# A graph layer's edge pass with another order within a pair: x added behind both normalisations, both one-hot transposes ahead of both edge products

## Chip, cores and metric

One core of one Trainium2 chip. The metric is the device time of one execution in microseconds; it is the median of three runs.

## The reference, cut to what matters

```python
h = jnp.maximum(_layernorm(x, axis=-1), 0.0)          # x: 6250 x 256
xf = layernorm(h @ ntm_w.T + ntm_b, norm_g, norm_b)   # 6250 x 128
edge_attr = rbf @ rtm_w.T + rtm_b                     # rbf: 106250 x 32
i, j = (edge_index[0], edge_index[1])                 # 106250 edges, sorted by j (dst)
cat = jnp.concatenate((xf[i], xf[j], edge_attr), axis=-1)
h = layernorm(cat @ l1_w.T + l1_b, ln_g, ln_b)
m = jax.nn.gelu(h, approximate=False) @ l2_w.T + l2_b
agg = jax.ops.segment_sum(m, j, num_segments=x.shape[0])
return x + agg @ mtn_w.T
```

All values are float32.

## The kernel before

A node phase makes two tables of 128 features per node, `p_table` (the source's share of `cat @ l1_w.T`) and `q_table` (the destination's). The edge pass then takes the 106,250 edges in 104 groups of 1,024, two groups (h = 0 and 1) to a pair, 52 pairs. Of each group GpSimd gathers the source rows, 128 a time, from `p_table`; SyncE loads the edge attributes and a window of 80 rows of `q_table`; VectorE compares destinations with the window to a one-hot matrix, TensorE transposes it (as bf16), ScalarE copies it into `edge_t`, and one product of `edge_t` with `win_q` gives the destination's and the attribute's share. VectorE adds the gathered rows, takes the reciprocal root of the variances that ScalarE summed, and normalises; ScalarE applies GELU; TensorE sums by window with the one-hot matrix (`sums`) and applies `l2` (`messages`). Eight groups ("virtual", one in 13) aren't gathered from the table: their p rows are computed from gathered rows of x in small parts (`part`, at two places of a pair) that share a PSUM bank with the result product. With a lag of three pairs, each pair also makes the 121 output rows of one unit: ScalarE copies them from `acc`, TensorE multiplies (`result_unit`), VectorE adds x (`add_x_unit`). Engines work in the order of their own programs and meet at semaphores, so the order within `pair` of each engine decides what waits.

Of the kernel before, what the change touches and what calls it, by code (L numbers as in the profile page):

```python
# [94 lines left out]
def bass_gnn_layer(nc, x, src, dst, rbf_t, ntm_w, ntm_b, rtm_w, rtm_b, norm_g, norm_b,  # L95
                   l1_w, l1_b, ln_g, ln_b, l2_w, l2_b, mtn_w, out):
    with ExitStack() as ctx:
# [215 lines left out]
        def later(n, least):  # L313

            return not isinstance(n, int) or n >= least
# [43 lines left out]
        def add_x_unit(dve, u, slot, again):  # L359

            dve.wait_ge(res_ready[again], u + 1)
            dve.wait_ge(x_u_in[again][slot], slot_turn(u, slot))

            if slot < 2 and later(u, 2):
                dve.wait_ge(o_out[again][slot], slot_loaded(u, slot) - 16)
            n = rows_of(u)
            nc.vector.tensor_tensor(out_u[0:n, slot, :], res_ps[0:n, :], x_u[0:n, slot, :], ALU.add)\  # L367
              .then_inc(fin_ready[again], 1)
# [105 lines left out]
        def pass_vector(dve, results=False):  # L474
# [11 lines left out]
            def window_start(g):  # L486
                return dve.value_load(base[0:1, bass.ds(g, 1)], min_val=0, max_val=NODES)
# [10 lines left out]
            def count_diagonal(g, h, slot):  # L498

                dve.wait_ge(oht_copied, g + 1)  # L500

                if later(g, 2):
                    dve.wait_ge(msg_ready, g - 1)
                nc.vector.tensor_scalar(diag[:, h, :], ident[0:WIN, 0:WIN], counts[:, slot:slot + 1], None, ALU.mult)\
                  .then_inc(diag_ready, 1)

            def add_sums(g, h):
                add_messages(g, h, window_start(g))
# [60 lines left out]
            def normalise(p, par, h, beside_rstd):  # L569


                n = 0
                dve.wait_ge(nt_step, NT_STEPS * (2 * p + h + 1))
                for a in range(2):
                    for t in range(a * HALF, (a + 1) * HALF):
                        if beside_rstd:
                            rstd_step(p, par, h + 1, n)
                            n += 1
                        ins = nc.vector.scalar_tensor_tensor(  # L579
                            z[:, par, h, t, :], z[:, par, h, t, :], nt[:, 1, 2 * h * GT + t:2 * h * GT + t + 1],  # L580
                            lng_ps, ALU.mult, ALU.mult)
                    ins.then_inc(norm_step, 1)
                    if beside_rstd:
                        rstd_step(p, par, h + 1, n)
                        n += 1
                    dve.wait_ge(norm_step, 4 * p + (2 * h + a + 1))
                    t = slice(a * HALF, (a + 1) * HALF)
                    nc.vector.tensor_tensor(  # L588
                        z[:, par, h, t, :], z[:, par, h, t, :],
                        lnb_ps.unsqueeze(1).to_broadcast([P, HALF, FEAT]),  # L590
                        ALU.add).then_inc(z_ready, 1)
                if beside_rstd:
                    for n in range(n, NT_STEPS):
                        rstd_step(p, par, h + 1, n)
# [32 lines left out]
            def pair(p, par, first, warm, last):  # L627
                if last:

                    for h in range(2):  # L630
                        add_gathered(p, par, h, warm)
                        if h == 1:
                            for before in range(2):
                                add_sums(2 * p - 2 + before, before)
                            for now in range(2):
                                count_diagonal(2 * p + now, now, 2 * par + now)
                        for n in range(NT_STEPS):
                            rstd_step(p, par, h, n)
                        normalise(p, par, h, False)
                    if results:  # L640
                        add_x_unit(dve, p - UNIT_LAG, 1 - par, 0)
                    return
                starts = []
                for h in range(2):
                    add_gathered(p, par, h, warm)
                    one_hot(2 * p + 2 + h, (2 * par + h + 2) % 4, not first)

                    if not first:
                        starts.append(window_start(2 * p - 2 + h))

                for n in range(NT_STEPS):
                    rstd_step(p, par, 0, n)
                    if not first and n >= NT_STEPS - 4:
                        h, part = divmod(n - (NT_STEPS - 4), 2)
                        if part:
                            add_messages(2 * p - 2 + h, h, starts[h])
                for h in range(2):
                    count_diagonal(2 * p + h, h, 2 * par + h)
                if results and p % 6 == 0 and p // 6 < len(VIRTUAL):
                    keep_root(p)  # L660
                normalise(p, par, 0, True)
                if results and later(p, UNIT_LAG):
                    add_x_unit(dve, p - UNIT_LAG, 1 - par, 0)
                normalise(p, par, 1, False)
                if results and p % 6 >= 2 and p // 6 + 1 < len(VIRTUAL):
                    stats(p // 6 + 1, range(2 * (p % 6 - 2), 2 * (p % 6 - 1)))

# [130 lines left out]
        def pass_tensor(pe, results=False):  # L798
# [44 lines left out]
            def part(p, place):  # L843
                if (p, place) not in PLACES:
                    return
                work, i = PLACES[p, place]

                if p >= UNIT_LAG:
                    pe.wait_ge(fin_ready[0], p - UNIT_LAG + place)
                if work == "T":  # L850
                    pe.wait_ge(v_relu, i + 1)
                    if i > 0:
                        pe.wait_ge(v_copied, 2 * i)
                    for half in range(2):
                        for t in range(2):
                            ins = nc.tensor.transpose(v_ps[:, (2 * half + t) * P:(2 * half + t + 1) * P],
                                                      h_v[:, t, half * P:(half + 1) * P], ident[:, :])
                    ins.then_inc(v_turned, 1)
                elif work == "Y":
                    pe.wait_ge(v_ht, i + 1)  # L860
                    for half in range(2):
                        ins = nc.tensor.matmul(v_ps[:, 0:2 * P], ntm_t[:, half, :], ht_v[:, half, :],  # L862
                                               start=(half == 0), stop=(half == 1))
                    ins.then_inc(v_y, 1)
                else:
                    pe.wait_ge(v_yc, 2 * i + 2)
                    for t in range(2):
                        nc.tensor.matmul(v_ps[:, t * FEAT:(t + 1) * FEAT], yc_v[:, t * P:(t + 1) * P],
                                         ab_t[:, 0:FEAT], start=True, stop=True)
                    for t in range(2):  # L870
                        ins = nc.tensor.matmul(v_ps[:, 2 * FEAT + t:2 * FEAT + t + 1], ysq_v[:, t * P:(t + 1) * P],
                                               ones[:, 0:1], start=True, stop=True)
                    ins.then_inc(v_p, 1)
# [10 lines left out]

            def pair(p, par, first, warm, last):
                for h in range(2):
                    if results and h == 1:
                        part(p, 0)
                    if not last:
                        transposes(2 * p + 2 + h, (2 * par + h + 2) % 4)  # L890
                    if h == 0 and not first:
                        for before in range(2):
                            messages(2 * p - 2 + before, before)
                    if not last:
                        product(2 * p + 2 + h, h, True)
                if results and not last and later(p, UNIT_LAG):
                    parts_read(p)
                    result_unit(pe, p - UNIT_LAG, 1 - par, 0)
                for h in range(2):
                    sums(2 * p + h, h, 2 * par + h, not first)  # L900
                    if results and h == 0:
                        part(p, 1)
                    if results and last and h == 0:
                        result_unit(pe, p - UNIT_LAG, 1 - par, 0)
# [648 lines left out]
```

## Time and profile before

| | us |
|---|---|
| median of 3 runs | 1103.42 (1101.87 to 1104.19) |
| profiled execution, its own time | 1101.52 |
| its span in the profile | 1099.7 |
| busy: PE / PEld | 863.3 (79%) / 788.3 (72%) |
| busy: DVE | 888.5 (81%) |
| busy: ACT | 652.1 (59%) |
| busy: POOL | 789.0 (72%) |

The mean granted TensorE clock was 0.803 of full speed. PE is the TensorE matmul, PEld its weight load, DVE is VectorE, ACT ScalarE, POOL GpSimd. Busy time is instructions' own time; the gap between two gathers on POOL is not counted as busy. The chain of work that ended last is made up of:

```profile
PE 39%; DVE 28%; issue 12%; POOL 10%; ACT 8%; DVEq 1%; DMA 1%; ACTq 0%; SPq 0%; POOLq 0%
```

### The profile page before, as it was taken

The page shows a single profiled execution, that of the slowest core. Times are in us where ns is not written, and L with a number is a line of the kernel's source. Part 1 is how long each engine was busy: PE and PEld are TensorE (multiplying, and loading weights), DVE is VectorE, ACT ScalarE, POOL GpSimd, SP SyncE. Part 2 cuts the span into 40 slices and gives each one's busy share as a digit, 9 for nine tenths or more (in the row PEclk, how much of TensorE's full clock was granted, in tenths as well). Part 3 has the DMA queues.
Part 4 walks back from the last instruction along what each step waited for, and adds up shares of the span by engine and source line. Part 5 has one row for each costly group of instructions (what it writes and reads, how often), then busy time and mean ns, then how long its engine had stood idle before and what let it go on. Part 6 is the DMA issues. An engine that isn't in the chain of part 4 may idle for free.

```text
span 1099.7 us, 21505 instructions
## 1 busy us (share of the span) xinstructions
PE 863.3 (79%) x5667; PEld 788.3 (72%) x5667; DVE 888.5 (81%) x3356; ACT 652.1 (59%) x2616; POOL 789.0 (72%) x845
## 2 busy tenths in 40 slices
PE   5995677878877787888878887888788878888764
PEld 3784576767767777777777776777677777777763
DVE  7876578788888888978797879787888878788884
ACT  3883555656566665666565656565566556666652
POOL 7774777777777777777777777777777776777720
PEclk9997778787888877787878778877878787888875
DMA  9974222232322323232323232232323232323220
GB/s 246 282 231 128 70 77 81 75 88 84 88 84 82 91 82 91 81 91 79 92 76 97 76 88 84 84 88 81 90 81 91 82 91 71 97 78 95 83 55 20
DMA packets 85546, 105.36 MB, mean 96 GB/s; under 512 B 27045, under 2 KB 67641, under 8 KB 85417
## 3 DMA queue, kind: packets, MB, share of 16 engines
q0 software_dynamic: 27616, 58.71, 18.8%
q1 hardware_dynamic: 56696, 45.01, 14.2%
q8 instruction: 49, 0.80, 0.3%
q14 instruction: 81, 0.66, 0.2%
q10 hardware_dynamic: 1104, 0.18, 0.1%
HBM read 90.95 MB, written 12.88 MB: 94 GB/s over the span
## 4 chain that ended last, share of the span: by engine, by line
PE 39%; DVE 28%; issue 12%; POOL 10%; ACT 8%; DVEq 1%; DMA 1%; ACTq 0%; SPq 0%; POOLq 0%
PE pre_ps L818 19%; DVE z L579 10%; POOL gath L463 10%; DVE z L588 5%; ACT gel L708 4%; PE agg_ps L839 4%; PE agg_ps L840 3%; DVE z L533 3%; PE agg_ps L1091 2%; PE oht_ps L356 2%; PE pre_ps L1118 2%; ACT edge_t L687 2%; DVE out_u L367 2%; DVE onehot L480 2%; PE oht_ps L862 1%
## 5 line engine op out<-in xcount | busy, mean ns | idle before, releaser
L463 POOL DMA_INDIRECT gath<-p_table,src_all x767 | 724.1, 944 | 246.0 <-issue 228.6
L818 PE MATMUL pre_ps<-win_q,edge_t 128*128 128x128 f32 x1664 | 286.7, 344 | 70.5 <-ACT edge_t L687 68.6
L818 PEld LDWEIGHTS pre_ps<-win_q,edge_t 128*128 128x128 f32 x1664 | 270.3, 254 | 79.2 <-ACT edge_t L687 79.2
L831 PE MATMUL agg_ps<-onehot,gel 128*128 128x80 f32 x1664 | 236.5, 294 | 73.8 <-ACT gel L719 68.1
L831 PEld LDWEIGHTS agg_ps<-onehot,gel 128*128 128x128 f32 x1664 | 220.8, 207 | 97.8 <-issue 49.9
L708 ACT ACTIVATE gel<-z 128x128 f32<-128x128 f32 x832 | 244.3, 298 | 31.0 <-DVE z L533 26.2
L719 ACT ACTIVATE gel<-z 128x512 f32<-128x512 f32 x208 | 126.9, 626 | 224.6 <-DVE z L588 217.7
L579 DVE SCALAR_TENSOR_TENSOR z<-z,nt,agg_ps 128x128 f32<-128x128 f32 x832 | 255.2, 341 | 0.2
L533 DVE TENSOR_TENSOR z<-pre_ps,gath 128x512 f32<-128x512 f32 x192 | 123.5, 680 | 43.7 <-DMA gath<-p_table,src_all 41.0
L708 ACT ACTIVATION_READ_ACCUMULATOR gel<-z 128x1 f32 x832 | 158.7, 191 | 0.0
L588 DVE TENSOR_TENSOR z<-z,agg_ps 128x512 f32<-128x512 f32 x208 | 142.8, 687 | 3.6
L687 ACT ACTIVATE edge_t<-oht_ps 80x1024 f32<-80x1024 bf16 x104 | 105.3, 1013 | 19.5 <-PE oht_ps L806 18.9
L806 PE MATMUL oht_ps<-ident_bf,onehot 128*80 128x128 bf16 x832 | 84.5, 261 | 39.6 <-DVE onehot L480 38.9
L806 PEld LDWEIGHTS oht_ps<-ident_bf,onehot 128*80 128x80 bf16 x832 | 71.1, 146 | 51.5 <-DVE onehot L480 46.9
L367 DVE TENSOR_TENSOR out_u<-oht_ps,x_u 121x256 f32<-121x256 f32 (+1 forms) x52 | 22.0, 424 | 102.2 <-PE oht_ps L356 102.0
L839 PE MATMUL agg_ps<-win_sum,ml_t 128*128 128x80 f32 x208 | 68.6, 433 | 26.4 <-ACT win_sum L696 26.3
L480 DVE TENSOR_TENSOR onehot<-agg_ps,rel 128x640 f32<-128x640 f32 x104 | 84.8, 816 | 0.0
L839 PEld LDWEIGHTS agg_ps<-win_sum,ml_t 128*128 128x128 f32 x208 | 53.2, 315 | 36.3 <-ACT win_sum L696 36.2
L1408 POOL DMA_INDIRECT x_v<-in_x,src_v x64 | 60.8, 950 | 19.4 <-issue 19.4
L840 PE MATMUL agg_ps<-diag,l2b_b 80*128 80x80 f32 x208 | 64.9, 415 | 0.0
L566 DVE SCALAR_TENSOR_TENSOR nt<-nt 128x8 f32<-128x8 f32 (+1 forms) x312 | 52.8, 169 | 7.2
L562 DVE TENSOR_TENSOR nt<-nt 128x8 f32<-128x8 f32 (+1 forms) x312 | 51.8, 166 | 5.5
(118 smaller groups left out, 959.0 us busy)
## 6 DMA issues: line engine op xcount, KB each, us to landing
edge_t<-in_rbf_t SPq DMA_DIRECT2D x104, 128.0 KB
gath<-p_table,src_all POOLq DMA_INDIRECT x767
x_u<-in_x SPq DMA_DIRECT2D x51, 121.0 KB
out<-out_u SPq DMA_DIRECT2D x51, 121.0 KB
x_s<-in_x SPq DMA_DIRECT2D x12, 512.0 KB, 6.0
win_q<-q_table SPq DMA_DIRECT2D x104, 40.0 KB
p_table<-gel SPq DMA_DIRECT2D x12, 256.0 KB, 4.2
q_table<-gel SPq DMA_DIRECT2D x12, 256.0 KB, 5.6
```

Of the source, the lines that this page charges most:

```text
L463: pool.indirect_dma_start(out=gath[:, par, h, t, :], out_offset=None, in_=p_table, in_offset=bass.IndirectOffsetOnAxis(ap=(src_all[:, g * ...
L480: nc.vector.tensor_tensor(onehot[:, slot, :, :], iota.unsqueeze(1).to_broadcast([P, GT, WIN]), rel[:, bass.ds(g * GT, GT)].unsqueeze(2).to ...
L533: nc.vector.tensor_tensor(z[:, par, h, t, :], pre_ps[:, h, :].rearrange("p (t f) -> p t f", t=GT)[:, t, :], gath[:, par, h, t, :], ALU.add ...
L579: ins = nc.vector.scalar_tensor_tensor(z[:, par, h, t, :], z[:, par, h, t, :], nt[:, 1, 2 * h * GT + t:2 * h * GT + t + 1], lng_ps, ALU.mu ...
L588: nc.vector.tensor_tensor(z[:, par, h, t, :], z[:, par, h, t, :], lnb_ps.unsqueeze(1).to_broadcast([P, HALF, FEAT]), ALU.add).then_inc(z_r ...
L687: nc.scalar.activation(edge_t[0:WIN, h, :], oht_bf[0:WIN, :], ACT.Copy, accum_out=counts[:, slot:slot + 1])\
L708: ins = nc.scalar.activation(gel[:, h, t, :], z[:, par, h, t, :], ACT.Square, accum_out=ssum[:, par, 2 * h * GT + t:2 * h * GT + t + 1])
L719: nc.scalar.activation(gel[:, h, t, :], z[:, par, h, t, :], ACT.Gelu)\
L806: ins = nc.tensor.transpose(oht_bf[0:WIN, t * P:(t + 1) * P], bf16_view(slot, t), ident_bf[:, :])
L818: ins = nc.tensor.matmul(pre_ps[:, h, t * FEAT:(t + 1) * FEAT], edge_t[:, h, t * P:(t + 1) * P], win_q[:, h, :], start=True, stop=True)
L831: ins = nc.tensor.matmul(win_ps[:, h, 0:WIN], gel[:, h, t, :], onehot[:, slot, t, :], start=(t == 0 and h == 0), stop=(t == GT - 1), skip_ ...
L839: nc.tensor.matmul(msg_ps(h), l2_t, win_sum[:, h, :], start=(h == 0), stop=False, skip_group_check=True)
```

## The change

VectorE normalises both groups of a pair before it adds x to the unit's result; it used to add x between the two. TensorE does the transposes of the first group, the messages of the previous pair, the first virtual part, the transposes of the second group, and then both edge products; it used to do the first product right behind the messages, and the virtual part and the second transposes behind that. All other engines, tiles and instructions are as they were.

```diff
@@ pass_vector, pair
                 normalise(p, par, 0, True)
+                normalise(p, par, 1, False)
                 if results and later(p, UNIT_LAG):
                     add_x_unit(dve, p - UNIT_LAG, 1 - par, 0)
-                normalise(p, par, 1, False)
@@ pass_tensor, pair
                 for h in range(2):
-                    if results and h == 1:
-                        part(p, 0)
                     if not last:
                         transposes(2 * p + 2 + h, (2 * par + h + 2) % 4)
                     if h == 0 and not first:
                         for before in range(2):
                             messages(2 * p - 2 + before, before)
-                    if not last:
+                    if h == 0 and results:
+                        part(p, 0)
+                if not last:
+                    for h in range(2):
                         product(2 * p + 2 + h, h, True)
```

## Rows read from the trace of the kernel before

**Rows 1.** The waits of POOL and DVE: us in total, times, longest us.

```profile
POOL gath L463 <- issue: 228.6, 750, 0.3
DVE out_u L367 <- PE oht_ps L356: 102.0, 45, 3.6
DVE z L533 <- DMA gath<-p_table,src_all: 41.0, 14, 4.3
```

**Rows 2.** The timeline of PE and DVE within one pair: start, us, what.

```profile
610.82 3.70 PE L818 MATMUL pre_ps<-win_q,edge_t 128*128 128x128 f32 x16
...
617.39 2.05 PE L818 MATMUL pre_ps<-win_q,edge_t 128*128 128x128 f32 x16 [1.20 <-ACT edge_t L687]
...
619.91 0.42 DVE L367 TENSOR_TENSOR out_u<-oht_ps,x_u 121x256 f32<-121x256 f32 x1 [2.57 <-PE oht_ps L356]
```

**Rows 3.** Gathers and VectorE's sums of them: ns min/median/max, first and last start.

```profile
L463 POOL DMA_INDIRECT gath<-p_table,src_all x767: 938/944/1126, 95.4 to 1054.2; - x192
...
L533 DVE TENSOR_TENSOR z<-pre_ps,gath x192: 657/682/693, 103.4 to 1074.9; 128x512 f32<-128x512 f32 x192
```

## The prediction

> In the edge pass the kernel is close to a balance of two sides. GpSimd issues a gather every 0.944 + 0.305 = 1.25 us and hardly ever waits for VectorE; VectorE waited 41.0 us for gathers, and 102.0 us, in 45 pairs, for the result product before it adds x [rows 1]. So a faster consumer side can't make the whole pass shorter than the gathers; it gains only what lies behind the last ones.
>
> Within a pair the old order runs the first edge product, then the second transposes, then idles 1.20 us until ScalarE has copied them, then the second product; the addition of x starts 2.57 us after VectorE had run dry [rows 2]. The new order hides that copy under the first product and gives VectorE the second normalisation (3.6 us) to do meanwhile. Nothing is added or removed in work. A pair bound by VectorE should lose about 2 to 2.5 us, from some 18.6 to 16.3. The gathers allow 18.3 on average, so most of the 102.0 us comes back as waits for gathers.
>
> What stays is the tail. Gathers end at 1055.2, but VectorE's last sum of a gathered half starts at 1074.9 [rows 3]: it trails by a whole pair. Group 99's last gather ended 24 x 1.25 = 30 us before the end, at 1025, and its sum ran at 1034.5; it could run 7 us earlier. Two more pairs, each about 1.8 us shorter, make it 10 to 11 us. Of the gathers' own waits perhaps 1 us goes.
>
> Sum: 1103.4 - 11 = 1092.5 us.
>
> On the other side, a virtual part behind the first message sums now waits for the addition of x, which comes 1 us later, and holds the second half's sums back, so that pairs get 0.1 us longer where VectorE is late: 1107 us.
>
> I predict 1092.5 us, 1087 to 1100, with chances 0.87 faster, 0.08 within 0.2%, 0.05 slower.

## The result and the profile after

The changed kernel took 1090.53 us (1090.33 to 1090.58, four runs) against 1102.77 us for the kernel before (1101.87 to 1104.19, four runs): 12.2 us less, a ratio of 0.9897 with a 95% interval of 0.9884 to 0.9909. The predicted time was 1092.5 us, with a range of 1087 to 1100.

The page of the kernel after: its span, busy times, the granted clock in 40 slices, and the shares of the chain that ended last.

```profile
span 1088.6 us, 21505 instructions
PE 886.0 (81%) x5667; PEld 825.9 (76%) x5667; DVE 894.2 (82%) x3356; ACT 663.4 (61%) x2616; POOL 788.8 (72%) x845
...
PEclk9996768667787688866867687768677867777765
...
POOL 54%; issue 20%; DVE 12%; PE 9%; DMA 2%; ACT 2%; DVEq 0%; SPq 0%; POOLq 0%; ACTq 0%
```

The number of instructions is what it was. The chain has changed hands: it was PE 39%, DVE 28% and POOL 10%, and now more than half of it is GpSimd, and "issue", which holds the gaps between its gathers, is 20%.

The waits of DVE, POOL and PE after the change (us in total, times, longest us).

```profile
DVE z L533 <- DMA gath<-p_table,src_all: 101.5, 40, 4.5
DVE onehot L480 <- PE agg_ps L831: 15.9, 12, 1.5
DVE out_u L367 <- PE oht_ps L356: 2.7, 2, 1.4
...
POOL gath L463 <- issue: 230.4, 756, 0.3
POOL gath L463 <- DVE z L533: 3.0, 10, 0.3
...
PE oht_ps L862 <- DVE out_u L367: 33.8, 15, 2.5
PE oht_ps L868 <- DVE out_u L367: 33.5, 15, 2.5
PE oht_ps L856 <- DVE out_u L367: 26.6, 14, 2.5
PE pre_ps L818 <- ACT edge_t L687: 5.0, 7, 1.2
```

Against [rows 1]: VectorE's wait for the result product fell from 102.0 to 2.7 us, and its wait for gathers rose from 41.0 to 101.5 us. GpSimd doesn't wait for VectorE beyond its regular gap of 0.30 us any more. TensorE's wait for the copied one-hot matrix is down from 68.6 us (the row below, of the kernel before) to 5.0 us, but it has a new one: 93.9 us in 44 virtual parts for the addition of x, which now comes behind the second normalisation.

```profile
PE pre_ps L818 <- ACT edge_t L687: 68.6, 53, 1.7
```

The same pair as in [rows 2], with the two products now in one run (timeline of PE: start, us, what, and idle time before it).

```profile
608.15 4.58 PE L818 MATMUL pre_ps<-win_q,edge_t 128*128 128x128 f32 x32
612.57 0.59 PE L356 MATMUL oht_ps<-ml_t,acc_u 128*121 128x256 f32 x2
613.00 1.91 PE L831 MATMUL agg_ps<-onehot,gel 128*128 128x80 f32 x16
617.16 2.08 PE L862 MATMUL oht_ps<-ht_v,ntm_t 128*128 128x256 f32 x4 [2.25 <-DVE out_u L367]
```

The result product starts 4.4 us after the first edge product; in [rows 2] the second product alone started 6.6 us after the first. The last line is the new wait: the virtual part stands idle for 2.25 us until x has been added.

The lines that answer to [rows 3] (ns min/median/max, first and last start).

```profile
L463 POOL DMA_INDIRECT gath<-p_table,src_all x767: 938/944/966, 94.7 to 1051.2; - x192
...
L533 DVE TENSOR_TENSOR z<-pre_ps,gath x192: 657/681/693, 102.8 to 1063.8; 128x512 f32<-128x512 f32 x192
```

This pair of lines holds the whole gain between the two profiled executions. The last gather starts 3.0 us earlier (1054.2 to 1051.2), and the last sum of gathered rows follows it by 12.6 us instead of 20.7, that is 8.1 us closer. Together that is 11.1 us, the difference of the two spans; what comes behind that sum takes 24.8 us in both. (It is 1.1 us less than the 12.2 us between the medians: the profiled execution of the kernel before took 1101.5 us, not 1102.8.)

How the pass itself runs is read from the additions of x, one to a pair. The first two lines are of the kernel before, 12 pairs apart, the next two of the kernel after, the same two pairs.

```profile
450.78 0.42 DVE L367 TENSOR_TENSOR out_u<-oht_ps,x_u 121x256 f32<-121x256 f32 x1 [1.57 <-PE oht_ps L356]
676.06 0.42 DVE L367 TENSOR_TENSOR out_u<-oht_ps,x_u 121x256 f32<-121x256 f32 x1 [1.48 <-PE oht_ps L356]
```

```profile
448.06 0.42 DVE L367 TENSOR_TENSOR out_u<-oht_ps,x_u 121x256 f32<-121x256 f32 x1
667.87 0.42 DVE L367 TENSOR_TENSOR out_u<-oht_ps,x_u 121x256 f32<-121x256 f32 x1
```

Before, 225.28 / 12 = 18.77 us a pair; after, 219.81 / 12 = 18.32 us. Twelve pairs hold two virtual groups, so GpSimd issues 22 x 8 = 176 gathers for them, which take 176 x 1.249 / 12 = 18.32 us a pair. After the change the pass runs at the gathers' pace. Before, it ran 0.45 us a pair slower than the gathers, and GpSimd, whose buffers hold two pairs, drew ahead with next to no waiting; that debt was paid behind the last gather, less what the last pairs, which have fewer virtual parts and took 16.2 to 18.3 us, made good. The additions of x show both: from the fifth (265.32 us before, 268.30 after) to the 42nd (957.83 and 945.93) the old order took 14.9 us more, and over the next six pairs it took 4.3 us less.

### The profile page after: what moved, and what is told of

Its sections match the earlier page's. It is cut to its first block, busy times and chain, and to the rows that moved or that the text cites. A ratio compares the mean times of both kernels' runs of the same rounds, so it can differ in the third digit from the quotient of the medians.

```text
span 1088.6 us, 21505 instructions
## 1 busy us (share of the span) xinstructions
PE 886.0 (81%) x5667; PEld 825.9 (76%) x5667; DVE 894.2 (82%) x3356; ACT 663.4 (61%) x2616; POOL 788.8 (72%) x845
## 4 chain that ended last, share of the span: by engine, by line
POOL 54%; issue 20%; DVE 12%; PE 9%; DMA 2%; ACT 2%; DVEq 0%; SPq 0%; POOLq 0%; ACTq 0%
POOL gath L463 54%; DVE z L579 4%; PE agg_ps L1092 2%; DVE z L588 2%; PE pre_ps L1119 2%; PE agg_ps L831 2%; ACT gel L708 1%; DMA gath<-p_table,src_all 1%; PE agg_ps L1125 1%; PE oht_ps L1104 1%; DVE nt L566 1%; DVE z L533 1%; DVE nt L564 1%; DVE nt L562 1%; DMA onehot<-in_l_w 0%
## 5 line engine op out<-in xcount | busy, mean ns | idle before, releaser
L831 PEld LDWEIGHTS agg_ps<-onehot,gel 128*128 128x128 f32 x1664 | 258.5, 238 | 51.0 <-ACT gel L719 23.8
L831 PE MATMUL agg_ps<-onehot,gel 128*128 128x80 f32 x1664 | 267.2, 324 | 35.1 <-ACT gel L719 28.7
L818 PE MATMUL pre_ps<-win_q,edge_t 128*128 128x128 f32 x1664 | 244.7, 315 | 7.0 <-ACT edge_t L687 5.0
L818 PEld LDWEIGHTS pre_ps<-win_q,edge_t 128*128 128x128 f32 x1664 | 238.1, 231 | 8.6 <-ACT edge_t L687 8.6
L533 DVE TENSOR_TENSOR z<-pre_ps,gath 128x512 f32<-128x512 f32 x192 | 125.4, 681 | 104.4 <-DMA gath<-p_table,src_all 101.5
L806 PE MATMUL oht_ps<-ident_bf,onehot 128*80 128x128 bf16 x832 | 99.4, 291 | 24.3 <-DVE onehot L480 24.2
L806 PEld LDWEIGHTS oht_ps<-ident_bf,onehot 128*80 128x80 bf16 x832 | 87.8, 171 | 34.5 <-DVE onehot L480 28.3
L480 DVE TENSOR_TENSOR onehot<-agg_ps,rel 128x640 f32<-128x640 f32 x104 | 84.8, 817 | 16.0 <-PE agg_ps L831 15.9
L862 PE MATMUL oht_ps<-ht_v,ntm_t 128*128 128x256 f32 x128 | 55.6, 579 | 33.8 <-DVE out_u L367 33.8
L839 PE MATMUL agg_ps<-win_sum,ml_t 128*128 128x80 f32 x208 | 62.9, 402 | 15.9 <-ACT win_sum L696 15.8
L862 PEld LDWEIGHTS oht_ps<-ht_v,ntm_t 128*128 128x128 f32 x128 | 33.0, 284 | 40.4 <-DVE out_u L367 36.0
L868 PE MATMUL oht_ps<-ab_t,yc_v 128*128 128x128 f32 x128 | 33.4, 408 | 33.5 <-DVE out_u L367 33.5
```

What stands on the lines that cost most here:

```text
L533: nc.vector.tensor_tensor(z[:, par, h, t, :], pre_ps[:, h, :].rearrange("p (t f) -> p t f", t=GT)[:, t, :], gath[:, par, h, t, :], ALU.add ...
L806: ins = nc.tensor.transpose(oht_bf[0:WIN, t * P:(t + 1) * P], bf16_view(slot, t), ident_bf[:, :])
L818: ins = nc.tensor.matmul(pre_ps[:, h, t * FEAT:(t + 1) * FEAT], edge_t[:, h, t * P:(t + 1) * P], win_q[:, h, :], start=True, stop=True)
L831: ins = nc.tensor.matmul(win_ps[:, h, 0:WIN], gel[:, h, t, :], onehot[:, slot, t, :], start=(t == 0 and h == 0), stop=(t == GT - 1), skip_ ...
L839: nc.tensor.matmul(msg_ps(h), l2_t, win_sum[:, h, :], start=(h == 0), stop=False, skip_group_check=True)
```

## Experiments

Six kernels ran: each half of the change alone, and all four orders (old, VectorE's half, TensorE's half, both) with half of the gathers left out.

### VectorE's half alone

```diff
                 normalise(p, par, 0, True)
+                normalise(p, par, 1, False)
                 if results and later(p, UNIT_LAG):
                     add_x_unit(dve, p - UNIT_LAG, 1 - par, 0)
-                normalise(p, par, 1, False)
```

> The kernel before with VectorE's half of the change alone: x is added behind both normalisations, TensorE keeps its old order. Theory A (the change only has to bring a pair below the 18.3 us that the gathers take on average; then GpSimd sets the pace and the rest is given back): VectorE normalises for 3.6 us while the result product comes up, so its wait goes as in the full change, pairs that are not held by gathers take about 16.4 us, and the time is 1089 to 1093 us, that is nearly all of the 12 us. Rival B (each half brings its share, the time shrinks with the work order of each pair): about 1096 us. Rival C (the gain is TensorE's, from the 1.2 us wait for the copy of the one-hot matrix): 1101 to 1103 us.

Measured: 1091.61 us (1090.94 to 1092.77), ratio to before 0.9907 (0.9890 to 0.9923). The interval covers the full change's ratio. VectorE waited 109.5 us for gathers. This is what theory A expected and what neither of the others allows.

### TensorE's half alone

```diff
                 for h in range(2):
-                    if results and h == 1:
-                        part(p, 0)
                     if not last:
                         transposes(2 * p + 2 + h, (2 * par + h + 2) % 4)
                     if h == 0 and not first:
                         for before in range(2):
                             messages(2 * p - 2 + before, before)
-                    if not last:
+                    if h == 0 and results:
+                        part(p, 0)
+                if not last:
+                    for h in range(2):
                         product(2 * p + 2 + h, h, True)
```

> The kernel before with TensorE's half of the change alone: both one-hot transposes and the first virtual part ahead of the two products, x is still added between the two normalisations. Theory A: the result product comes about 1.2 us earlier, VectorE still waits about 1.3 us for it, pairs that are not held by gathers take about 17.5 us; that is below 18.3, so gathers set the pace here too, and only the last two or three pairs are 1 us longer than in the full change: 1092 to 1096 us. Rival B (shares that add up): about 1097 us. Rival C (all of the gain is TensorE's): 1089 to 1091 us.

Measured: 1091.84 us (1091.26 to 1092.41), ratio 0.9903 (0.9887 to 0.9920). The median lies 0.2 us under the stretch that theory A gave, so it fits theory A within the spread, and it is as good as the other half. VectorE's waits in it:

```profile
DVE z L533 <- DMA gath<-p_table,src_all: 103.0, 36, 4.3
DVE out_u L367 <- PE oht_ps L356: 28.5, 21, 2.5
```

VectorE still waits for the result product in 21 pairs, 28.5 us in all, and it costs nothing that shows. Each half alone brings 11 us and both together bring 12 us, so they are no shares that add up: each runs into the same stop.

### The kernel before with half of the gathers

Only tiles 0 to 3 of each gathered group are gathered, and these rows are added to tiles 4 to 7 as well; the number of instructions of the other engines is as it was. The edit, cut to the gathers and the sums:

```diff
-                    for t in range(GT):
+                    for t in range(HALF):
                         if last and g * GT + t >= REAL_TILES:
...
-                    unread = EDGE_TILES - REAL_TILES if isinstance(p, int) and (p, h, a) == (PAIRS - 1, 1, 1) else 0
-                    dve.wait_ge(gathered[par][h][a],
+                    unread = 0
+                    dve.wait_ge(gathered[par][h][0],
...
-                        gath[:, par, h, t, :], ALU.add).then_inc(sum_ready, 1)
+                        gath[:, par, h, 0:HALF, :], ALU.add).then_inc(sum_ready, 1)
```

> The kernel before with half of the gathers left out: of each gathered group GpSimd gathers only tiles 0 to 3, and VectorE adds these also to tiles 4 to 7. The work of all engines but GpSimd and the DMA is unchanged, and GpSimd (384 gathers of 1.25 us, 480 us) can't be the limit any more. Theory A: the old order's pairs take 18.6 to 18.8 us all through, in the head too where VectorE had waited 41 us for gathers: 1080 to 1098 us. Rival D (gathers are no limit, neither before nor after): 1100 to 1103 us, and the change is worth 12 us with or without them.

Measured: 1081.5 us (one run). Twelve pairs of it, by its additions of x:

```profile
430.74 0.42 DVE L367 TENSOR_TENSOR out_u<-oht_ps,x_u 121x256 f32<-121x256 f32 x1 [1.46 <-PE oht_ps L356]
656.01 0.43 DVE L367 TENSOR_TENSOR out_u<-oht_ps,x_u 121x256 f32<-121x256 f32 x1 [1.46 <-PE oht_ps L356]
```

That is 225.27 / 12 = 18.77 us a pair, the same as with all gathers: in the middle of the pass the old order was its own limit. The lighter DMA traffic doesn't make a pair shorter either, and a gather takes as long as before (median 945 ns, with all of them 944). The 21 us come from the head: the sixth addition of x starts at 261.94 us instead of 283.05, 21.1 us earlier, and the last one 20.1 us earlier (1073.78 against 1093.83), so the tail gave nothing. Rival D falls.

### The changed kernel with half of the gathers

> The changed kernel with the same half of the gathers left out. Theory A: the new order's own pair, about 16.5 us, now shows in every pair: 960 to 990 us, so the change is worth 100 to 130 us where gathers set no pace, against 12 us where they do. Rival D: 1088 to 1091 us. Rival E (the new wait of TensorE for the addition of x, 94 us in all, has become the limit beside the gathers): pairs of 18 us and more, above 1060 us.

Measured: 1004.1 us (one run), 77.4 us less than the old order with the same gathers. Rivals D and E fall as the main account, but so does the size in theory A: its 960 to 990 us was missed by 14 us. 36 pairs, from 201.65 to 814.68, took 17.03 us each where 16.5 were expected. Twelve of them took 18.06 to 18.42 us, one took 17.38 us, and the other 23 took 15.80 to 16.90 us, 16.34 on average. The chain of waits across the start of a long one:

```profile
540.24 1.04 DVE z L579 x4
...
542.20 0.13 DVE out_u L367
542.34 0.04 issue
542.38 1.22 PE oht_ps L868 x4
543.60 0.64 PE oht_ps L871 x4
544.25 3.54 PE agg_ps L831 x16
547.79 0.21 PE oht_ps L806 x2
```

The chain goes from the second normalisation through the addition of x to the virtual part (L868, L871), the second half's window sums (L831) and the next pair's transposes (L806). The price of rival E is there, as a part of the pair that only comes to light when gathers set no pace. The window sums are also slow in this stretch. This view gives the TensorE clock that was granted, for six stretches of the same kernel: length, PE busy, clock, DMA share, GB/s.

```profile
519.00:523.60 4.60, 4.60 (x32) 0.73 0.18 52
524.00:526.00 2.00, 1.94 (x17) 1.00 0.29 89
527.00:529.00 2.00, 2.00 (x23) 1.00 0.37 124
542.40:547.70 5.30, 5.30 (x26) 0.50 0.19 59
547.70:551.80 4.10, 4.10 (x29) 0.50 0.12 32
554.00:556.00 2.00, 2.00 (x19) 1.00 0.42 117
```

After TensorE had stood still for 2.46 us (to 542.38) its clock was 0.50, the 1.2 GHz level, through the sums and the next transposes and messages; there 16 sums took 3.68 us, where 16 at 2.4 GHz took 1.91 us. A wait of the same length doesn't always bring this. Here are two such waits of the same kernel, with the sums behind each (timeline of PE):

```profile
202.12 1.13 PE L862 MATMUL oht_ps<-ht_v,ntm_t 128*128 128x256 f32 x4 [2.46 <-DVE out_u L367]
203.08 1.91 PE L831 MATMUL agg_ps<-onehot,gel 128*128 128x80 f32 x16
```

```profile
542.38 1.22 PE L868 MATMUL oht_ps<-ab_t,yc_v 128*128 128x128 f32 x4 [2.46 <-DVE out_u L367]
544.11 3.68 PE L831 MATMUL agg_ps<-onehot,gel 128*128 128x80 f32 x16
```

Behind the first wait the clock was 1.00 (202.20 to 205.00 us), and that pair took 16.79 us; the pair with the second took 18.36 us. In all twelve long pairs the sums behind the wait were slow, wholly or in part, and no pair whose sums there took 1.91 us was longer than 16.8 us. So the trace ties the long pairs to the lower clock behind the wait and not to the wait by itself; no run changed one without the other.

### Each half of the change, with half of the gathers

> VectorE's half of the change alone (x added behind both normalisations), with half of the gathers left out (tiles 4 to 7 of each group get the rows of tiles 0 to 3). Theory A (both halves brought the same 11 us only because gathers cap them; underneath they are unequal): VectorE's wait for the result product is gone, TensorE's 1.2 us wait for the copy of the one-hot matrix stays but VectorE normalises over it; pairs of 16.3 to 16.9 us and some of 18.4, where a virtual part waits for the addition of x: 995 to 1020 us, within 15 us of the full change without the gathers' limit. Rival (the halves are really equal, each worth half): about 1043 us.

Measured: 996.4 us (one run), inside the expected stretch. Its 36 pairs from 202.81 to 809.41 took 16.85 us each. Fourteen of them are over 17 us long, against 13 with both halves, but twelve of the fourteen took 17.20 to 18.07 us where the long pairs with both halves took 18.06 to 18.42 us.

> TensorE's half of the change alone (both one-hot transposes and the first virtual part ahead of the two products), with half of the gathers left out. Theory A: the result product comes 1.2 us earlier, VectorE still waits for it in most pairs; pairs of 17.3 to 18 us, 17.6 on average: 1025 to 1050 us, clearly slower than VectorE's half, and still below the 18.3 us that all gathers would take, which is why it too gave the whole gain there. Rival (the halves are really equal): the same as VectorE's half within 5 us.

Measured: 1019.0 us (one run), 6 us under the expected stretch; the same 36 pairs, 201.99 to 826.31, took 17.34 us each. The halves are unequal, as theory A says, and the other rival (equal within 5 us) falls. VectorE's waits for the result product in TensorE's half and then in VectorE's half:

```profile
DVE out_u L367 <- PE oht_ps L356: 55.2, 42, 2.7
```

```profile
DVE out_u L367 <- PE oht_ps L356: 2.7, 2, 1.4
```

| order | all gathers, us | half of the gathers, us | own pair, us |
|---|---|---|---|
| before | 1102.8 | 1081.5 | 18.77 |
| TensorE's half | 1091.8 | 1019.0 | 17.34 |
| VectorE's half | 1091.6 | 996.4 | 16.85 |
| both | 1090.5 | 1004.1 | 17.03 |

The last column is the pair with half of the gathers. All gathers take 18.32 us a pair: the three new orders are under it, whatever their own pair is, and with all gathers they take 1090.5 to 1091.8 us.

## Why the prediction was right, and where its steps were off

The main cause of the 12.2 us: with the old order the pairs took 18.77 us in the middle of the edge pass, while GpSimd's gathers need 18.32 us a pair. VectorE and TensorE fell behind the gathers by 0.45 us a pair, and what was left of that backlog had to be worked off when the gathers were over. With the new order the two engines' own pair is 17.03 us (measured with half of the gathers left out), so that the pass runs at the gathers' 18.32 us and the backlog is gone: the last sum of gathered rows comes 12.6 us behind the start of the last gather instead of 20.7. With half of the gathers left out the same change took 77.4 us off (1081.5 to 1004.1 us), against 12.2 us with all of them. The gathers' limit hides the other 65 us. (Each time with half of the gathers is one run.)

**That the gathers bound what could be gained: right, and the step that mattered.** GpSimd's busy share, 72%, lies below VectorE's and TensorE's and says nothing of it. What told was that its 767 gathers came every 1.25 us and that its waits for VectorE were 7.0 us in all, 2.2 us beyond the regular 0.30 us gap, so it had almost nothing to gain from faster consumers. The Trainium skill, "Perfetto Trace Analysis", section "Identifying the Most-Contended Engine", takes the occupancy percentage as the measure for Vector, Scalar and GPSIMD and the highest one as the engine to work on. By that rule VectorE (81% before, 82% after) would be the limit; here the measurement decides otherwise for the kernel after: its chain is 54% GpSimd, and with half of the gathers left out it fell from 1090.5 to 1004.1 us. The kernel before, the same instructions in another order, fell by 21 us only, all of it in the head of the pass.

**That most of the wait for the result product would come back as waits for gathers: right.** VectorE's 102.0 us for the product became 2.7 us, and its 41.0 us for gathers became 101.5 us. Sixty of the 99 us that were freed show up there; 15.9 us are a new wait for the window sums before VectorE makes the next one-hot matrix.

**The tail, 10 to 11 us: right in sum (11.1 us in the trace), by terms that were off against each other, which is in part luck.** The prediction had three terms: 1 us for waits of the gathers themselves, 7 us for the last sum of group 99, which two more pairs of groups follow, and 1.8 us for each of these two pairs. The first was 3.0 us: the last gather came that much earlier, 2.2 us of it from waits for VectorE that are gone, and 0.7 us from an earlier first gather, which lies in code that is the same (in the two kernels with one half of the change that start was 95.3 and 96.2 us, so this is spread and not gain). The second was 6.6 us: behind group 99 the prediction counted 24 gathers where the trace has 23 (group 100 is virtual and not gathered from the table, and the last group has seven), so that its last gather ended at 1026.4 us and not at 1025. Both together show in that sum: it came at 1024.98 us, after a wait of 3.54 us for its gather, where it had been at about 1034.6, 9.6 us earlier. The last sum of all came 11.1 us earlier, so that the two pairs between gave 1.5 us in all and not 3.6.

**The pair of 16.3 us: too short, and this is the term that was mis-sized.** A pair that no gather holds was to fall from some 18.6 to 16.3 us; with half of the gathers left out it fell from 18.77 to 17.03 us on average, 1.7 us and not 2 to 2.5. Of 36 pairs 23 took 15.8 to 16.9 us, but twelve took about 18.3. What was left out is the path that the prediction named only as a danger: the second virtual part waits until x is added, and the second half's window sums and the next pair's transposes stand behind it. It was put at 0.1 us a pair. In the changed kernel it is 93.9 us in 44 parts, up to 2.5 us each. By the trace with half of the gathers, most of its price is not the wait but TensorE's clock behind it: where the clock was 0.50, the 16 window sums took 3.68 instead of 1.91 us and the pair 18.36 us, and where it was 1.00 behind a wait of the same 2.46 us, the pair took 16.79 us. All twelve long pairs have such slow sums. Twelve pairs of 36 that are 2.0 us longer make about 0.7 us a pair, which is an estimate from these times. It costs next to nothing in the 1090.5 us, because VectorE waits for gathers anyway.

**That both parts of the change bring the gain together: needed correction.** The prediction gave VectorE the second normalisation as filler and TensorE the hidden copy, and summed what both do to a pair. Either is enough. With x added behind both normalisations and TensorE's order left alone the kernel took 1091.61 us; with TensorE's new order alone, 1091.84 us. Where gathers were no limit, the first took 996.4 us and the second 1019.0 us, and both together 1004.1 us, which is 7.8 us more than VectorE's half by itself. Most of that lies in the middle of the pass (17.03 against 16.85 us a pair, 6.4 us over 36 pairs): with VectorE's half alone about as many pairs are long, but most of these are 1 us shorter, and TensorE's waits for the addition of x are 56.6 us in 35 parts against 77.4 us in 45. Why TensorE's order costs this is not settled. The mean granted clock also differs (0.852 without it, 0.810 with it), but no run set the clock apart from the order, and each of these three is a single run.

## What to carry to other kernels

An engine that is busy for 72% of the time can be the one that limits: add the regular gap between its instructions, and ask how much it waits for anybody. When a producer with deep buffers and its consumers are within 2 or 3% of each other, price a faster consumer by the backlog behind the producer's last piece, not by its waits times the number of pairs; here 102.0 us of visible wait were worth 12.2. And before a combined reordering is kept, try its halves alone: once the other limit is reached, the second half brings little. Here it was worth 1 us, about the spread of the runs, and without the gathers' limit one half by itself was faster than both.

## What the runs showed of the hardware that was not expected

TensorE's granted clock fell although the same work was done in less time: from a mean of 0.803 to 0.755 over the whole kernel. With VectorE's half alone it was 0.816, with TensorE's half alone 0.751, so it goes with TensorE's new order. With half of the gathers left out it went the same way, by less: 0.801 with the old order and 0.794 with TensorE's half, 0.852 with VectorE's half and 0.810 with both. The same 5,667 matmuls were busy for 886.0 us instead of 863.3. In the changed kernel both edge products and the result product are one run, and the virtual part behind them follows an idle stretch of up to 2.5 us; granted clock in four stretches of one pair (length, then busy times and counts of PE, PEld, DVE, ACT, POOL, then the clock, DMA share and GB/s):

```profile
610.50:612.60 2.10, 2.10 (x21) 2.10 (x21) 2.10 (x11) 1.07 (x3) 1.79 (x2) 1.00 0.39 116
613.00:615.00 2.00, 1.91 (x17) 1.75 (x15) 1.93 (x7) 0.52 (x1) 1.69 (x2) 1.00 0.54 152
617.20:619.00 1.80, 1.80 (x4) 1.47 (x5) 1.76 (x6) 0.23 (x1) 1.36 (x2) 0.50 0.38 114
619.00:622.40 3.40, 3.40 (x18) 3.37 (x17) 2.14 (x4) 3.13 (x18) 2.62 (x3) 0.50 0.34 103
```

The clock was 1.00 before the idle stretch that ended at 617.16 us and 0.50 behind it. The Trainium skill, "TensorE: Matmul & The Clock Gate", Part 1, section "What's actually happening", lists two states, 1.2 and 2.4 GHz, and ties them to how busy the engine has been of late; these rows agree with the two levels and with a fall behind an idle stretch. The fall doesn't follow each time: in the changed kernel with half of the gathers left out, the clock was 1.00 behind an idle stretch of 2.46 us that ended at 202.12 us, and 0.50 behind one of the same length that ended at 542.38 us. That TensorE's half alone, which has no such wait for the addition of x, also ran at 0.751 shows that this wait is not the only thing that lowers it, and no run here tells what else does.
